# A graph network on one core: GpSimd's last two programs written out, place lookups moved, one power a step, shorter lags, one ScalarE normalisation

### Which function is being tuned?

```python
x = layernorm(x + L0(x))      # L0: heads' softmax over the edges of each target
x = layernorm(x + L1(x))      # L1: attention over edges, gated skip, projection back
# L0
messages = h_fwd[src] * direction[:, 0:1] + h_rev[src] * direction[:, 1:2]
exp_scores = exp(leaky_relu(scores) - scores.max(axis=0))
norm = exp_scores / (segment_sum(exp_scores, dst)[dst] + 1e-10)
outs = [segment_sum(messages * norm[:, hd:hd+1], dst) for hd in range(H)]
# L1
m = x @ W_n2m.T; q, k, v from m; e = (edge_attr @ W_edge.T) @ We.T
alpha = softmax over each target of (q[dst] * (k[src] + e)) * scale
out = segment_sum((v[src] + e) * alpha, dst)
beta = sigmoid(concat([out, x_r, out - x_r]) @ Wbeta.T)
out = (beta * x_r + (1 - beta) * out) @ W_m2n.T
```

### What was edited?

- Node stage: the first of the four row tiles of a group is normalised by ScalarE, as scale times x plus a shift; VectorE makes that shift (one small operation a group) and normalises three tiles. Consumers wait for both engines.
- GpSimd takes the bounds of its indirect transfers from a register set once, in all stages.
- Segment and attention stage: GpSimd's program is written out instead of looped. The indirect transfers then read their indices straight from the tables, and VectorE's copies of indices are dropped.
- The lookups of places go to one table for all chunks. 49 of the 196 are issued in the segment stage, one a step. The attention stage issues three a step, four in each of its first eight.
- Attention stage: the two powers of a step (128x8 and 128x4 elements) become one of 128x12, which serves one chunk's first and another's second normalisation. The longest lag goes from 10 to 7 steps, most others fall by three (that of the statistics and first powers from 3 and 4 to 1), and several engines' lists are reordered.

```diff
...
+def unrolled(n, *stages):
+    for s in range(n + max(back for _, back in stages)):
+        for fn, back in stages:
+            if 0 <= s - back < n:
+                fn(s - back, (s - back) % U, (s - back) // U)
...
+        place_of = S("places_found", [P, T], I32)
+        AHEAD = CH
         tables_stored = nc.alloc_semaphore("tables_stored")
+        found = [nc.alloc_semaphore(f"found{j}") for j in range(G)]
...
+        def find(k, bound):
+            if k >= G:
+                nc.gpsimd.wait_ge(found[k % G], 16 * (k // G))
+            gather(place_of[:, k:k + 1], place, srcr_i[:, k:k + 1], bound, found[k % G])
         def turned(c, turn, eng, sems_, slot, k=16):
...
+                    sem_wait(sp, first_ready, c, back=U)
...
+                    sem_wait(dve, first_ready, c, back=2)
+                    h = slot % 2
+                    v.scalar_tensor_tensor(shift[:, h:h + 1], mv[:, h, 0, 0:1], -1.0, rstd[:, h, 0:1], ALU.mult, ALU.mult).then_inc(shift_ready, 1)
                     sem_wait(dve, x2_b, c, back=U)
-                    for j in range(G):
+                    for j in range(1, G):
                         last = v.tensor_scalar(x1[:, slot, j, :], xin[:, slot, j, :], mv[:, slot % 2, j, 0:1],
                                                rstd[:, slot % 2, j:j + 1], ALU.subtract, ALU.mult)
...
+                    if j0 == 0:
+                        sem_wait(dve, first_ready, c)
...
+                    sem_wait(pool, first_ready, c, back=2)
...
+                        gather(rows[:, b, j, :], x, index[:, j:j + 1], last_node, gathered)
                 def fetch_b(c, b):
                     for j in range(G // 2, G):
-                        gather(rows[:, b, j, :], x, index[:, j:j + 1], N - 1, gathered)
+                        gather(rows[:, b, j, :], x, index[:, j:j + 1], last_node, gathered)
                 def place_a(c, b):
...
+                    sem_wait(pe, first_ready, c)
                     sem_wait(pe, xT_ready, c, back=1)
...
+                def normalise_first(c, slot, turn):
+                    h = slot % 2
+                    sem_wait(act, shift_ready, c)
+                    sem_wait(act, x2_a, c, back=U)
+                    a.activation(x1[:, slot, 0, :], xin[:, slot, 0, :], ACT.Identity, bias=shift[:, h:h + 1],
+                                 scale=rstd[:, h, 0:1]).then_inc(first_ready, 1)
...
-                pipeline(act, NGA, (take_xT, 2), (squares_b, 5), (take_xr, 3), (gate_a, 4), (final, 7), (gate_b, 4), (squares_a, 4),
+                pipeline(act, NGA, (take_xT, 2), (squares_b, 5), (normalise_first, 1), (take_xr, 3), (gate_a, 4), (final, 7), (gate_b, 4), (squares_a, 4),
                          m=CH, twice=True, slow=[(take_sources_0, 4), (take_sources_1, 5)])
...
             @block.gpsimd
             def _(pool):
+                g = nc.gpsimd
+                last_node = g.to_reg(N - 1)
                 def fetch(c, slot, turn):
-                    sem_wait(pool, index_ready, c)
                     sem_wait(pool, total_ready, c, back=U)
-                    if isinstance(c, int) and c == 0:
+                    if c == 0:
                         pool.wait_ge(zeroed, 1)
                     pool.sem_inc(issued, 1)
                     for j in range(G):
-                        gather(rows[:, slot, j, :], x, index[:, slot, j:j + 1], N - 1, rows_in[slot])
-                pipeline(pool, CH, (fetch, 0))
+                        gather(rows[:, slot, j, :], x, last_i[:, c * G + j:c * G + j + 1], last_node, rows_in[slot])
+                def find_first(c, slot, turn):
+                    find(c, last_node)
+                unrolled(CH, (fetch, 0), (find_first, 0))
...
-                def indices(c, slot, turn):
-                    turned(c, turn, dve, rows_in, slot, 16 * G)
-                    v.tensor_copy(index[:, slot, :], last_i[:, part(c)]).then_inc(index_ready, 1)
...
-                pipeline(dve, CH, (indices, 0), (scan, 2), (divide, 3), (take_exps, 0), (add_rows, 3))
+                pipeline(dve, CH, (scan, 2), (divide, 3), (take_exps, 0), (add_rows, 3))
...
                 g.memset(edge[:, :, :, R:R + 1], 1.0).then_inc(prepared, 1)
                 pool.wait_ge(prepared, 6)
-                def find(c, slot, turn):
-                    sem_wait(pool, index_ready, c)
-                    turned(c, turn, pool, moved, slot, 16 * G)
+                last_node, last_place = g.to_reg(N - 1), g.to_reg(EP - 1)
+                def move(c, slot, turn):
+                    pool.wait_ge(rows_in[slot], 32 * (turn + 1))
+                    for j in range(G):
+                        pool.wait_ge(found[j], 16 * (c + 1))
                     pool.sem_inc(issued, 1)
                     for j in range(G):
-                        gather(placed[:, slot, j:j + 1], place, place_index[:, slot, j:j + 1], N - 1, place_in[slot])
-                def move(c, slot, turn):
-                    pool.wait_ge(place_in[slot], 16 * G * (turn + 1))
-                    pool.wait_ge(rows_in[slot], 32 * (turn + 1))
-                    pool.sem_inc(issued, 1)
-                    for j in range(G):
-                        gather(rows[:, slot, 0, G - 1 - j, :], touched, placed[:, slot, j:j + 1], EP - 1, moved[slot])
-                def rstd_1(c, slot, turn):
+                        gather(rows[:, slot, 0, G - 1 - j, :], touched, place_of[:, c * G + j:c * G + j + 1], last_place, moved[slot])
+                def find_rest(c, slot, turn):
+                    reach = lambda c: min(AHEAD + 3 * c + min(c, 2 * U), T)
+                    for k in range(reach(c), reach(c + 1)):
+                        find(k, last_node)
+                def rstds(c, slot, turn):
                     h = slot % 2
                     sem_wait(pool, var1_ready, c)
+                    sem_wait(pool, var2_ready, c, back=LATE)
                     sem_wait(pool, rstdm_ready, c, back=2)
                     sem_wait(pool, xs_ready, c, back=2)
-                    g.tensor_tensor(rstd1[:, h, :], var1[:, h, :], power[:], ALU.pow).then_inc(rstd1_ready, 1)
-                def rstd_2(c, slot, turn):
-                    h = slot % 2
+                    sem_wait(pool, out_ready, c, back=LATE + 2)
+                    g.tensor_tensor(rstd[:, h, :], var[:, h, :], power[:], ALU.pow).then_inc(rstd_ready, 1)
+                def rstds_end(c, slot, turn):
+                    if not isinstance(c, int) or c + LATE < CH:
+                        return
+                    h = 1 - slot % 2
                     sem_wait(pool, var2_ready, c)
                     sem_wait(pool, out_ready, c, back=2)
-                    g.tensor_tensor(rstd2[:, h, :], var2[:, h, :], power[:, 0:G], ALU.pow).then_inc(rstd2_ready, 1)
-                def write(c, slot, turn):
+                    g.tensor_tensor(rstd[:, h, 2 * G:3 * G], var[:, h, 2 * G:3 * G], power[:, 0:G], ALU.pow).then_inc(rstd_ready, 1)
+                def write_a(c, slot, turn):
                     sem_wait(pool, out_ready, c)
-                    sem_wait(pool, place_out_ready, c)
                     pool.sem_inc(issued, 1)
-                    for j in range(G):
-                        scatter(out, out_index[:, slot, j:j + 1], xo[:, slot, j, :], N - 1, written[slot])
-                pipeline(pool, CH, (rstd_1, 4), (find, 0), (rstd_2, 9), (write, 10), (move, 1))
+                    for j in range(G // 2):
+                        scatter(out, first_i[:, c * G + j:c * G + j + 1], xo[:, slot, j, :], last_node, written[slot])
+                def write_b(c, slot, turn):
+                    for j in range(G // 2, G):
+                        scatter(out, first_i[:, c * G + j:c * G + j + 1], xo[:, slot, j, :], last_node, written[slot])
+                unrolled(CH, (move, 0), (write_a, 7), (rstds, 1), (rstds_end, 1 + LATE), (write_b, 7), (find_rest, 0))
                 for s in range(U):
                     pool.wait_ge(written[s], 16 * G * len(range(s, CH, U)))
...
-                pipeline(pe, CH, (source, 5), (scores, 7), (target, 5), (gates, 8), (values, 7), (queries, 6), (keys, 6),
-                         (skips, 6), (edges, 4), (outputs, 8))
+                pipeline(pe, CH, (source, 2), (scores, 4), (gates, 5), (target, 2), (values, 4), (queries, 3), (keys, 3),
+                         (skips, 3), (edges, 1), (outputs, 5))
...
-                    sem_wait(act, rstd2_ready, c)
-                    for j in range(G):
-                        last = a.activation(xo[:, slot, j, :], tile_pairs(6)[:, j, :], ACT.Copy, scale=rstd2[:, slot % 2, j:j + 1])
+                    sem_wait(act, rstd_ready, c, back=-LATE)
+                    for j in range(G):
+                        last = a.activation(xo[:, slot, j, :], tile_pairs(6)[:, j, :], ACT.Copy,
+                                            scale=rstd[:, 1 - slot % 2, 2 * G + j:2 * G + j + 1])
                     last.then_inc(out_ready, 1)
...
```

(85 more changed lines are left out.)

3 lines of the change are left out of this document (removed).

### What does the profiler show before the change?

The page is one execution under the profiler, slowest core; times in us unless marked ns, Lnnn a source line. Parts: engine busy times, 40 slices in busy tenths (PEclk is TensorE's granted clock), DMA queues, the critical chain, the costliest instruction groups (busy, mean ns, idle before and its releaser), DMA issues. The chain is left out here.

```text
span 2528.2 us, 46929 instructions
## 1 busy us (share of the span) xinstructions
PE 2137.4 (85%) x9753; PEld 1431.4 (57%) x9753; DVE 2183.8 (86%) x6578; ACT 1680.2 (66%) x5003; POOL 1927.4 (76%) x1895
## 2 busy tenths in 40 slices
PE   2999999999999999994787752998889888988994
PEld 1667667666667676663565531555445445544553
DVE  3999999999999999986999963988878887888882
ACT  0778777787777787784555531666666666666674
POOL 1888888888888888885655647788888888888743
PEclk8999999999999999995657755999999999999997
DMA  2677777777777777753555542333333333333311
GB/s 72 193 240 241 245 237 244 239 236 236 236 240 241 242 240 243 236 202 121 173 163 169 164 169 71 102 109 113 97 100 111 110 99 100 110 109 97 105 40 36
DMA packets 185955, 412.85 MB, mean 163 GB/s; under 512 B 67077, under 2 KB 90648, under 8 KB 185884
## 3 DMA queue, kind: packets, MB, share of 16 engines
q1 hardware_dynamic: 135060, 335.15, 40.5%
q0 software_dynamic: 50176, 76.79, 11.3%
q10 hardware_dynamic: 648, 0.15, 0.0%
HBM read 258.09 MB, written 180.12 MB: 173 GB/s over the span
## 5 line engine op out<-in xcount | busy, mean ns | idle before, releaser
L816 ACT ACTIVATE node_squares<-node_x 128x256 bf16<-128x256 f32 x784 | 317.5, 407 | 219.4 <-DVE node_x L584 219.2
L741 PE MATMUL banks<-w_out,node_xrT 128*128 128x257 f32 x1568 | 371.8, 380 | 0.0
L741 PEld LDWEIGHTS banks<-w_out,node_xrT 128*128 128x128 f32 x1568 | 297.8, 190 | 124.8 <-issue 93.3
L663 POOL TENSOR_TENSOR node_rstd<-node_var,node_power 128x8 f32<-128x8 f32 x196 | 329.3, 1680 | 38.0 <-DVE node_var L598 28.0
L584 DVE SCALAR_TENSOR_TENSOR node_x<-banks,node_beta,node_x 128x256 f32<-128x256 f32 x784 | 338.7, 477 | 9.5 <-ACT node_beta L801 5.8
L573 DVE TENSOR_SCALAR node_x<-node_x,node_mean_var,node_rstd 128x256 f32<-128x256 f32 x784 | 322.0, 470 | 4.5 <-POOL node_rstd L663 4.5
L441 POOL DMA_INDIRECT s_rows<-in_x,s_index x196 | 196.0, 1000 | 134.3 <-DVE s_index L910 68.5
L960 ACT ACTIVATE s_weighted<-msgs,s_exp 128x64 f32 (+1 forms) x784 | 192.4, 333 | 139.5 <-DVE s_exp L914 139.5
L552 DVE BATCH_NORM_STATS2 node_stats<-node_x 128x6 f32<-128x256 f32 x784 | 273.4, 410 | 6.9 <-DMA node_x<-in_x 6.9
L725 PE MATMUL banks<-ident,node_x 128*128 128x128 f32 x1568 | 215.0, 280 | 74.5 <-DVE node_x L573 74.3
L445 POOL DMA_INDIRECT out<-a_out,a_out_index x196 | 217.8, 1111 | 54.8 <-issue 54.5
(11 more groups left out here) (221 smaller groups left out, 5305.5 us busy)
## 6 DMA issues: line engine op xcount, KB each, us to landing
node_x<-in_x SPq DMA_DIRECT2D x196, 512.0 KB
out<-node_out SPq DMA_DIRECT2D x195, 512.0 KB, 2.7
src_rows<-m_rows SPq DMA_DIRECT2D x49, 512.0 KB
touched<-s_total SPq DMA_DIRECT2D x49, 512.0 KB
a_rows<-src_rows SPq DMA_DIRECT2D x49, 512.0 KB, 3.8
a_rows<-touched SPq DMA_DIRECT2D x49, 512.0 KB, 4.7
s_mask<-mask_rows SPq DMA_DIRECT2D x49, 128.0 KB
a_mask<-mask_rows SPq DMA_DIRECT2D x49, 128.0 KB
```

Source lines behind the costliest of these rows:

```text
L663: g.tensor_tensor(rstd[:, h, :], var[:, h, :], power[:], ALU.pow).then_inc(rstd_ready, 1)
L741: last = t.matmul(banks[:, 4 + j, 0:D + 1], xrT[:, slot % 2, j * P:(j + 1) * P], w_out[:], start=True, stop=True)
L816: a.activation(sq[:, slot, j, :], x2[:, slot, j, :], ACT.Square, accum_out=ssq[:, slot, j:j + 1]).then_inc(ssq_ready, 1)
```

### How long did it take before?

| | before |
|---|---|
| time, median of 3 | 2532.42 us (2529.85 to 2533.42) |
| profiled execution, its own time | 2529.85 us |
| its span in the profile | 2528.2 us |
| PE busy | 2137.4 us (85%) |
| DVE busy | 2183.8 us (86%) |
| ACT busy | 1680.2 us (66%) |
| POOL busy | 1927.4 us (76%) |

### Did it help?

The kernel now needs 4.0% less time.

| | before | after |
|---|---|---|
| time, median | 2531.14 us (2528.21 to 2533.42, 4 runs) | 2431.07 us (2429.3 to 2431.54, 4 runs) |
| span in the profile | 2528.2 us | 2429.5 us |
| PE, DVE, ACT, POOL busy | 2137, 2184, 1680, 1927 us | 2117, 2156, 1797, 1920 us |

The ratio is 0.9604, with a 95% interval of 0.9587 to 0.9621: 100 us less.

A forecast was written before the change was run, and what follows sets the result against it. The prediction took GpSimd to set the attention stage's pace and VectorE that of the segment and node stages. Its terms, 81 + 30 + 8 + 25 = 144 us less, gave 2388 us, range 2340 to 2445.

The forecast's parts named there:

- The step's size: Attention stage: GpSimd needs about 17.0 us, level with PE, so the step falls from 19.35 to 17.7 us.
- The allowance of 0.7 us: Attention stage: steps of 17.7 us expected over GpSimd's 17.0 us, because two full engines never mesh.
- 49 steps times 1.65 us is 81 us: Attention stage: each of 49 steps becomes 1.65 us shorter, 81 us in all.
- The head: Start of the attention stage: first lookup to first power needs some 15 us instead of 44, 30 us less.
- The segment stage: Segment stage: VectorE loses an index copy of about 0.16 us a chunk, 8 us; GpSimd absorbs 49 lookups.
- The node stage: Node stage: one normalisation leaves VectorE, a small operation comes; 0.13 us on 196 steps, 25 us.
- The strongest way to a slower kernel: VectorE and GpSimd wait for each other: attention steps 20.5 us, node steps 5.6 us, about 2570 us; slower: 0.05.

### Why was the prediction right, and where its terms were off?

The prediction was 2388 us within 2340 to 2445; the kernel took 2431.07 us. The direction was right, and so was the engine that sets the attention step. The expected gain of 144 us was 44 us too large: all four terms were, and 10.7 us at the end of the last stage, which no term had, made up for a part. The measured time lies 14 us below the upper end of the range.

**The main cause: a lookup taken out of GpSimd's step.** A lookup is an indirect transfer in which GpSimd fetches the places of 128 source nodes. The prediction said that GpSimd's load sets the attention step and that taking out a lookup and part of the power shortens it from 19.35 to 17.7 us. The traces show 19.40 and 17.67 us between powers from 1700 to 2300 us. With all lookups put back into the attention stage, a step ahead of their use, and all else as changed, the kernel took 2488.38 us: 57 of the 100 us were gone, and the middle step was 18.98 us. This one load is the largest part of the gain. The powers, made two again, cost 16.6 us; this was measured on top of lookups put back right before their use, where GpSimd waits 2.6 us a step for them, so it is the less sure figure. The rest was measured one by one too: the row tile that ScalarE took over 20 us, the shorter lags 13 us, the written-out program and the bounds in a register nothing. The four add up to 106 us for a gain of 100, so they overlap a little.

**The step's size was partly luck.** The prediction added up 17.0 us of work for GpSimd and let 0.7 us be lost because TensorE would need as much. In the trace GpSimd needs 17.5 us itself (14.3 us busy and 3.2 us of pauses), and TensorE is busy 16.3 us a step (555.34 us in 34 steps), not 17.1 (its granted clock there was 1.00, against 0.96 before). What was not foreseen is that the three lookups left would take 1230 instead of 1078 ns each, 0.46 us a step, and the power 2.31 instead of 2.1 us. The allowance of 0.7 us happened to cover both.

**The step that failed: 49 steps times 1.65 us is 81 us.** The step was right and the count was wrong. The distances of the 49 powers:

| | before | after |
|---|---|---|
| first 6 distances, mean | 13.3 us | 14.8 us |
| next 39, mean | 19.4 us | 17.7 us |
| last 3, mean | 15.6 us | 17.3 us |

The 39 full steps gave 64 us. The others gave 14 us back, which leaves 49.6 us. Steps in which not all engines had work were short before too, and in the changed kernel the first six are longer: each of the first three by 0.6 us, what the wider power takes more while there is no second power to save, and the next three by 7.2 us in all. About half of that are waits for VectorE's variances in front of the powers, 6.9 us against 3.2 us before. The lags are not the reason: with the old ones put back the first six distances are 14.7 us on average.

With the old lags the middle step stayed at 17.66 us and the kernel took 2443.74 us, so the lags are worth 12.7 us net and no part of the step. They give 17.1 us at the stage's start and 3.9 us of the 10.7 at its end, and take 8.7 us between the first and the last power. What gave the other 6.8 us at the end was not tried.

**The head: 30 us expected, 18.3 us found.** The prediction let the first power follow some 15 us after the stage's first transfer, instead of 44. It followed after 22.8 us (1488.56 to 1511.39 us), and the first transfer itself comes 5.4 us after the stage's first operation instead of 2.2, since the first move waited 4.1 us for its rows to land. Twelve transfers (two moves of four with four lookups between) took until 1503.9 us; and then GpSimd stood for 7.5 us though its operand was ready at 1504.3 us (what the trace shows there stands in the last section). The same pause, 7.2 us, stood in the trace before, in front of the same power, and could have been read there. With the old lags put back the first power came 45.4 us after the first operation, against 28.3 us: the shorter lags are 17.1 of the 18.3 us.

**The segment stage: 8 us expected, 0.7 us found.** It was right that 49 lookups hide behind the stage's other work: without them the stretch was 0.8 us shorter. It was wrong that VectorE's freed index copy shortens it. With the copies gone VectorE waits for TensorE in front of its scans instead. Its waits of the changed kernel from 1160 to 1460 us:

```profile
DVE s_running L959 <- PE banks L1012: 4.0, 16, 0.3
DVE s_running L959 <- issue: 1.2, 7, 0.2
```

Before there were 0.9 us of the first kind in 300 us. Busy 97% of the time, VectorE looked like the limit, but the chain goes through TensorE. Its twelve products for the next scan start when this scan is over, at 1284.15 us in one step of the changed kernel, and end at 1286.98 us; the next scan starts at 1287.17 us. The copy had lain beside them, so the step was 6.68 us with it (1300.20 to 1306.88 us in the kernel before) and is 6.68 us without it (1280.49 to 1287.17 us). TensorE's granted clock there was 0.60 to 0.64, so mostly the lower of its two levels, 1.2 GHz.

**The node stage: 25 us expected, 19.4 us found.** The distance of the powers went from 5.48 to 5.37 us, and with the tile back on VectorE it is 5.49 us again and the kernel took 2451.0 us, 20 us more. The prediction named TensorE and GpSimd as what stands close behind VectorE. Nearly all of GpSimd's time is taken now. Its groups of the changed kernel from 340 to 960 us:

```profile
L689 POOL TENSOR_TENSOR node_rstd<-node_var,node_power 128x8 f32<-128x8 f32 x115 | 193.9, 1687 | 3.8 <-DVE node_var L622 2.4
L452 POOL DMA_INDIRECT m_rows<-in_x,m_index x116 | 125.1, 1079 | 29.3 <-issue 13.9 <-DVE node_var L586 9.9 <-POOL node_out L708 5.1
L456 POOL DMA_INDIRECT place<-m_value,m_place_index x116 | 122.1, 1053 | 28.2 <-issue 14.1 <-POOL node_out L708 5.2 <-DVE node_var L586 4.6
L708 POOL TENSOR_SCALAR node_out<-node_x,node_rstd 128x256 f32<-128x256 f32 x230 | 120.1, 530 | 0.3
```

A power, two transfers and two row tiles are 4.9 us of the step, and 17 us in the 620 are still waits for VectorE's variances; before the power itself 18.1 us of waiting in the kernel before are down to 3.8 us. VectorE stayed as full as it was, 613 of 620 us: the small operation that makes ScalarE's shift took 301 ns and not about 150, and VectorE's small variance took 359 ns instead of 170. Together that is as much as the 472 ns of the tile, and VectorE's busy time fell only from 5.43 to 5.33 us a step. TensorE was busy 597 us. Which of the three sets this step was not tried by a run. ScalarE, busy 564 us, took the tile without becoming a limit.

**The strongest way to a slower kernel** was that statistics, variance, power and scales in one step make the engines wait for each other. It did not happen in full steps: in the stage's middle GpSimd waits 2.8 us in 600 us for the variance. It shows only in the first steps, with the 6.9 us above.

### What carries over to other kernels?

Where an engine issues transfers, count its pauses with its busy time before deciding who sets the step, and move issues to a stage where that engine has room; keep their results at least a step ahead of their use, since a lookup just ahead of its move cost 112 us more here than one a step ahead. A saving per step is worth its size only in steps that are full: read the distances at the beginning and at the end of a stage before multiplying. A freed engine is worth as much as the distance to the next one, and an engine that is busy 97% of the time can still stand in a chain with another: take a small operation out only after looking at what the next one waits for.

### What did the runs show of the hardware?

A transfer that GpSimd issues takes longer beside some VectorE operations and not beside others. One step of the changed kernel in order of time, GpSimd first, then VectorE:

```profile
1908.10 1.27 POOL L456 DMA_INDIRECT out<-a_out,first_i  x1 [0.30 <-issue]
1909.68 1.58 POOL L452 DMA_INDIRECT places_found<-place,srcr_i  x1 [0.30 <-issue]
1911.56 1.43 POOL L452 DMA_INDIRECT places_found<-place,srcr_i  x1 [0.31 <-issue]
1913.30 1.00 POOL L452 DMA_INDIRECT places_found<-place,srcr_i  x1 [0.31 <-issue]
1914.60 1.00 POOL L452 DMA_INDIRECT a_rows<-touched,places_found  x1 [0.30 <-issue]
```

```profile
1907.30 1.28 DVE L1481 TENSOR_TENSOR_SCAN a_running<-a_decay_weight,a_running,a_weighted_v 128x512 f32<-128x512 f32 x1
1908.49 1.26 DVE L1489 TENSOR_TENSOR_SCAN a_running_weight<-a_decay_weight,a_running_weight 128x512 f32<-128x512 f32 x1
1909.67 0.67 DVE L1496 TENSOR_TENSOR a_beta_difference<-a_beta,a_difference 128x512 f32<-128x512 f32 x1
1910.37 0.69 DVE L1502 TENSOR_TENSOR a_mix_T<-a_beta_difference,a_message_T 128x512 f32<-128x512 f32 x1
1911.42 0.69 DVE L1510 TENSOR_TENSOR a_message_T<-a_running,a_reciprocal 128x512 f32<-128x512 f32 x1 [0.36 <-ACT a_reciprocal L1360]
1912.15 0.69 DVE L1517 TENSOR_TENSOR a_difference<-a_xr_T,a_message_T 128x512 f32<-128x512 f32 x1
```

Beside these VectorE operations, which read two tensors from SBUF, the issue takes 1.27 to 1.58 us, otherwise 1.00 us. The length goes with what runs when the transfer begins: from 1700 to 2100 us, 69 transfers began during such an operation and 49 of them took over 1.1 us, up to 1.91 us, while none of the other 180 did. Those 49 ended 0.8 to 0.95 us after the operation during which they began. Of the 20 that stayed short, 17 began in the last 0.25 us of the operation and three together with it. With the old lags and another order of GpSimd's list the lookups took 1000 ns on average and the writes 1199 ns: the cost goes with the place in the step, not with the kind of transfer. The Trainium skill, "SBUF — State Buffer", section "Who interferes with whom", says that a VectorE instruction with two SBUF inputs contends with a GpSimd instruction that reads SBUF. The trace agrees, by the 1.58 us against 1.00 us; that it is the read of the indices that waits was not tried on its own.

The other direction shows too. In the node stage VectorE's small variance (128x4) took 170 ns before and 359 ns after; at 706.38 us it lasted 0.40 us and ended within 0.03 us of GpSimd's transfer. In that stretch 101 of 116 such operations took over 0.25 us, and each of them ended within 0.06 us of a transfer's end; in the kernel before none of 114 took so long. So a part of what the tile freed on VectorE was lost: its busy time stayed at 613 of 620 us.

The pause of 0.30 us between two transfers is the same in a hardware loop, in a written-out program, and with the bound in a register.

The first power of the attention stage starts some 7 us after GpSimd could have begun it, in the kernel before, in the changed one and in the runs with other lags alike (7.0 to 7.5 us). No wait for another engine stands there, but one record of GpSimd's own queue does, under the power's line:

```profile
L1173 POOLq MODIFY_POOL_CONFIG  x2: 37/37/37, 1504.0 to 1504.0; - x2
```

The kernel before has it at 1542.7 us, 7.1 us before its power. The only other such record under a power or a maximum stands in front of the maximum over all partitions that ends the node stage, at 1124.8 us, and there GpSimd stands still for 5.7 us. No power after the first has one. So the idle time goes with a change of what GpSimd runs, to the maximum and back to the power. A kernel without that maximum was not run, so that the change is the cause is not shown.
